# One signal per step from TensorE, one-hot tiles freed in two lots, later edge features and last rows moved in a four-layer GNN kernel

## The edit

In layer 1 TensorE raises one semaphore (`L0 steps`) per step, after the transposes of the step; everything that waited for a transpose, a count, an MLP product or a used one-hot tile there waits for it. The doubled steps go, and four steps of the MLP alone follow the 52 chunks; ScalarE takes its operations of a step in another order. In the other layers one-hot tiles are told as used in two lots (four and three of the seven). In layer 3 TensorE raises `hidden summed` once per chunk, and the edge features are turned two chunks ahead. In the last layer it raises one semaphore per group of chunks for the rows in and one or two for the rows out. Layer 2's multiplied chunks move from 1, 7, ... 49 to 3, 9, ... 51; the last layer has 23 of them in place of 22. Layer 3's last rows go to another tile, and their gathers no longer wait for pair 8 of each slot but for pair 1.

```diff
+MULTIPLIED = {0: list(range(7, NCH, 4)), 1: list(range(3, NCH, 6)), 2: [n * NCH // 19 for n in range(19)], 3: [n * (NCH - 1) // 22 for n in range(23)]}
 FETCHED = {layer: [c for c in range(NCH) if c not in some] for layer, some in MULTIPLIED.items()}
...
-DOUBLE = (37, 41, 45, 49)
-UNITS = {c: [c + sum(d < c for d in DOUBLE) + n for n in range(1 + (c in DOUBLE))] for c in range(NCH)}
+LOT = 4
...
-            return n if n > 0 else None
+            n = m * NU + u - len(onehot[layer])
+            return n // NU * 2 + (1 if n % NU < LOT else 2) if n >= 0 else None
...
+        l3_out_ends = [c for group in l3_groups for n, c in enumerate(group) if n >= 1 or len(group) == 1]
+        l3_out_of = {c: 1 + sum(1 for end_of in l3_out_ends if end_of < c) for c in range(NCH)}
+
         def n_last_rows(layer, part):
...
+        def stepped(c):
+
+            return S("L0 steps"), c + 1
+
+        def tile_free(m, u):
+
+            before, at_u = divmod(m * NU + u - len(onehot[0]), NU)
+            return stepped(multiplied_at(before, 1, at_u) + 1)
+
+        def multiplied_at(m, hf, u):
+
+            return MULTIPLIED[0][m] - (3, 2)[u >= LOT] - 2 * (hf == 0)
...
             for g, c in enumerate(FETCHED[2]):
                 if g >= 4:
                     read = FETCHED[2][g - 4]
-                    pool.wait_ge(S("hidden summed", read % 2), past(n_same(FETCHED[2], read)))
...
-                pool.wait_ge(S("L2 pair stored", slot), past(8, 32))
-            last_rows(2, agg, D)
+                pool.wait_ge(S("L2 pair stored", slot), past(1, 32))
+            last_rows(2, arena[:, 0:NV], D)
...
-            def l0_unit(u):
-
-                i, k = u // 2, u % 2
+            for c in range(NSTEP):
+                i, k = c // 2, c % 2
+                if c in FETCHED[0]:
+                    last = l0_in(c)
+                if COUNTED <= c < COUNTED + NB:
+                    l0_count(c)
+                l0_ends(c)
+                if 0 < c <= NCH:
+                    last = l0_out((c - 1) // 2, (c - 1) % 2)
                 if i >= 2:
-                    l0_norm_transpose(i - 2, k)
+                    last = l0_norm_transpose(i - 2, k)
+                last.then_inc(S("L0 steps"), 1)
                 if k == 0 and 1 <= i <= NIT:
                     l0_mlp2(i - 1)
                 if i < NIT:
                     l0_mlp1(i, k)
-
-            for c in range(NCH):
-                if c in FETCHED[0]:
-                    l0_in(c)
-                if COUNTED <= c < COUNTED + NB:
-                    l0_count(c)
-                l0_ends(c)
-                if c:
-                    l0_out((c - 1) // 2, (c - 1) % 2)
-                for u in UNITS[c]:
-                    l0_unit(u)
                 if c == 0:
                     pe.wait_ge(*stage("h0 split"))
                 l0_multiply_after(c)
-            l0_out(NIT - 1, 1)
             pe.wait_ge(S("evacuated", 1), n_evacuated(0, NIT))
...
-                    if hf == 1:
+                    if hf == 1 and u in (LOT - 1, NU - 1):
...
             def l2_chunk(c):
                 k = c % 2
-                if c + 1 < NCH:
-                    ea_transposes(c + 1)
                 pe.wait_ge(S("eaT copied", k), past(c // 2 + 1))
                 pe.wait_ge(S("hidden made", k), past(c // 2))
-                nc.tensor.matmul(P[:, 2 + k, :], W[:, W1B, :], eaT[k][:, :], start=True, stop=True) \
-                    .then_inc(S("ea product made", k), 1)
+                last = nc.tensor.matmul(P[:, 2 + k, :], W[:, W1B, :], eaT[k][:, :], start=True, stop=True)
                 if c in FETCHED[2]:
                     g = FETCHED[2].index(c)
                     pe.wait_ge(S("gathered", g % 4), n_gathered(2, g // 4 + 1, g % 4))
                     for j in range(J):
                         last = nc.tensor.matmul(P[:, 2 + k, j::J], pair(g % 2, g // 2 % 2, j), ident[:, :],
                                                 start=False, stop=True, skip_group_check=True)
-                    last.then_inc(S("hidden summed", k), 1)
+                if c + 2 < NCH:
+                    last = ea_transposes(c + 2)
+                last.then_inc(S("hidden summed", k), 1)
             pe.wait_ge(*stage("w1a split"))
-            ea_transposes(0)
+            for c in range(2):
+                ea_transposes(c).then_inc(S("hidden summed", c), 1)
             for m, c in enumerate(MULTIPLIED[2]):
                 multiply(2, m, 0, 4)
...
+                if c + 1 not in l3_in_of:
+                    last.then_inc(S("L3 rows in"), 1)
...
-                act.wait_ge(S("out transposed", k), n_out_transposed(layer, i + 1))
+                if layer == 0:
+                    act.wait_ge(*stepped(2 * i + k + 1))
+                else:
+                    act.wait_ge(S("L3 rows out"), l3_out_of[2 * i + k])
                 act.wait_ge(S("scan stored", k), n_scan_stored(layer, i))
...
             def squares2(i):
-                act.wait_ge(S("mlp2 made"), i + 1)
+                act.wait_ge(*stepped(2 * i + 3))
                 nc.scalar.activation(mlp2[i % 2], PF[:, 2 * CH:4 * CH], ACT.Square).then_inc(S("squares2 made"), 1)
             def gelu2(i, k):
                 n, slot = i // 2, i % 2
-                act.wait_ge(S("norm transposed"), 2 * i + k + 1)
+                act.wait_ge(*stepped(2 * i + k + 4))
                 if k == 0:
...
-            def l0_unit(u):
-
-                i, k = u // 2, u % 2
+            for c in range(NSTEP):
+                i, k = c // 2, c % 2
+                if 0 < c <= NCH:
+                    evacuate(0, (c - 1) // 2, (c - 1) % 2, 6)
+                if k and 1 <= i <= NIT:
+                    squares2(i - 1)
+                l0_first_quarters_after(c)
                 if i >= 2:
                     gelu2(i - 2, k)
+                l0_onehots_after(c)
                 if i < NIT:
                     gelu1(i, k)
-
-            for c in range(NCH):
-                for u in UNITS[c]:
-                    if u % 2 and 1 <= u // 2 <= NIT:
-                        squares2(u // 2 - 1)
-                if c:
-                    evacuate(0, (c - 1) // 2, (c - 1) % 2, 6)
-                l0_onehots_after(c)
-                for u in UNITS[c]:
-                    l0_unit(u)
-                l0_first_quarters_after(c)
-            evacuate(0, NIT - 1, 1, 6)
             def copy_channels(dst, need, done, part):
...
-                    copy_eaT(c + 1)
-                if c in FETCHED[2]:
-                    act.wait_ge(S("hidden summed", k), past(n_same(FETCHED[2], c)))
-                else:
-                    act.wait_ge(S("ea product made", k), past(i + 1))
+                act.wait_ge(*l2_done(c))
                 nc.scalar.activation(arena[:, at(i, k)], P[:, 2 + k, :], ACT.Identity, bias=cols[:, LB1:LB1 + 1]) \
                     .then_inc(S("hidden made", k), 1)
+                if c + 2 < NCH:
+                    copy_eaT(c + 2)
             copy_eaT(0)
+            copy_eaT(1)
             for m, c in enumerate(MULTIPLIED[2]):
                 if m >= 2:
...
-                    g = FETCHED[0].index(c)
-                    dve.wait_ge(S("in transposed", g % 2), n_in_transposed(0, g // 2 + 1))
+                    dve.wait_ge(*stepped(c))
                     made = P[:, 5, :]
                 dve.wait_ge(S("scanned", 1 - k), n_scanned(0, i + k))
-                dve.wait_ge(S("out transposed", k), n_out_transposed(0, i))
+                if c >= 2:
+                    dve.wait_ge(*stepped(c - 1))
                 v.tensor_tensor_scan(scanb[k][:, :], keep[:, at(i, k)], made,
...
-                    if u % 2 and 1 <= u // 2 <= NIT:
-                        norms2(u // 2 - 1)
+                if c % 2 and c // 2:
+                    norms2(c // 2 - 1)
                 l0_onehots_after(c)
                 l0_ends(c)
+            norms2(NIT - 1)
             for hf, (ne, nn) in zip(halves, ((B0, (NPAIR - 1) * 128 + NLAST), (HALF, (NPAIR - 1) * 128))):
...
-                       for layer, rows_in in ((0, last0), (2, agg[:, 0:NV]), (3, w1n_rows))}
+                       for layer, rows_in in ((0, last0), (2, arena[:, 0:NV]), (3, w1n_rows))}
...
```

More of the change, by code:

```diff
@@ L56 @@
 NQ = NIT // 2
+NSTEP = NCH + 4
 BLANK = range(NCH - 12, NCH)
@@ L61 @@
 NU = -(-NB // 4)
-MULTIPLIED = {0: list(range(7, NCH, 4)), 1: list(range(1, NCH - 1, 6)), 2: [n * NCH // 19 for n in range(19)], 3: [c for c in range(NCH) if c % 12 in (0, 2, 5, 7, 9)]}
+MULTIPLIED = {0: list(range(7, NCH, 4)), 1: list(range(3, NCH, 6)), 2: [n * NCH // 19 for n in range(19)], 3: [n * (NCH - 1) // 22 for n in range(23)]}
 FETCHED = {layer: [c for c in range(NCH) if c not in some] for layer, some in MULTIPLIED.items()}
@@ L98, in build @@
             "damp made": 1, "diff made": 1, "logits made": 1,
-            "ea product made": 1, "ea transposed": 1, "eaT copied": 1, "eu made": 1,
+            "eaT copied": 1, "eu made": 1,
```

(93 more changed lines are left out.)

4 lines of the change are left out of this document (removed).

## The computation

```python
h = relu(layernorm(x))                       # layer 1 (L0 in the code)
msg = h[src] * edge_weight[:, None]
mean = segment_sum(msg, dst, N) / maximum(deg, 1)[:, None]
x = x + h @ W_self.T + b_self + mean @ W_neigh.T + b_neigh

h = relu(layernorm(x))                       # layer 2 (L1)
d = gelu(layer_norm(edge_attr_3 @ Wd1 + bd1))      # the feature MLP
d = gelu(layer_norm(d @ Wd2 + bd2))
logits = (h @ W1)[dst] - (h @ W2)[src] + d
a = segment_softmax(logits, dst)
x = x + segment_sum(a * ((h @ W3)[src] + d), dst, N)

h = relu(layernorm(x))                       # layer 3 (L2)
msg = _mlp(concat([h[src], edge_attr_64]))
agg = segment_sum(msg, dst, N) / maximum(cnt, 1)[:, None]
x = x + _mlp(concat([h, agg]))

h = relu(layernorm(x))                       # last layer (L3)
x = x + segment_sum(h[src], dst, N)
```

## Baseline

| | |
|---|---|
| median of 3 runs (lowest) | 1962.37 us (1957.53 us) |
| profiled execution, its span | 1954.74 us, 1952.9 us |
| PE / DVE / ACT / POOL busy | 75% / 79% / 48% / 65% |
| chain that ended last: POOL, DVE, PE, issue | 31%, 26%, 20%, 16% |
| gathers of source rows (L723) | 1168, 980 ns each |
| granted TensorE clock, mean | 0.881 |

### One profiled run, no edit

One profiled execution on the slowest core, in us unless ns is written; L12 is line 12 of the kernel. 1 busy time (PEld: TensorE's weight loads), 2 busy tenths in 40 slices (PEclk: granted clock), 3 DMA queues, 4 the chain that ended last, 5 costly groups with the idle time before them and its releaser, 6 DMA issues.

```text
span 1952.9 us, 22511 instructions
## 1 busy us (share of the span) xinstructions
PE 1461.0 (75%) x6831; PEld 1167.8 (60%) x6831; DVE 1539.9 (79%) x2419; ACT 939.6 (48%) x1219; POOL 1273.7 (65%) x1304
## 2 busy tenths in 40 slices
PE   1088887978666777777774299999986539999993
PEld 0077776867554555555553177777765328887772
DVE  6978888767656889998996967777769668999994
ACT  1055554545248766777742144455438414444440
POOL 6877776766215777777776077777750717777776
PEclk9999998989867888898886599999996559999996
DMA  5537773433322665665555134344456413434433
GB/s 133 119 85 190 191 201 97 127 103 111 93 76 82 189 184 170 189 191 169 183 179 157 24 83 98 82 97 94 97 108 205 125 32 76 108 92 109 101 88 80
DMA packets 269791, 240.14 MB, mean 123 GB/s; under 512 B 146060, under 2 KB 215069, under 8 KB 269421
## 3 DMA queue, kind: packets, MB, share of 16 engines
q1 hardware_dynamic: 224189, 171.16, 30.4%
q0 software_dynamic: 41312, 53.83, 13.8%
q10 hardware_dynamic: 4176, 13.78, 1.8%
HBM read 126.46 MB, written 112.17 MB: 122 GB/s over the span
## 4 chain that ended last, share of the span: by engine, by line
POOL 31%; DVE 26%; PE 20%; issue 16%; DMA 3%; ACT 3%; DVEq 0%; POOLq 0%; ACTq 0%; SPq 0%
POOL gathered L723 30%; PE psum L944 6%; DVE spare L1867 3%; PE psum L1119 3%; PE psum L898 2%; PE psum L1066 2%; POOL arena L775 2%; DVE scan_ring L2216 2%; DVE spare L2216 1%; DVE arena L2067 1%; DVE arena L2084 1%; DMA gathered<-table,idx 1%; DVE scan_ring L1851 1%; DVE rs L1828 1%; PE psum L1021 1%
## 5 line engine op out<-in xcount | busy, mean ns | idle before, releaser
L723 POOL DMA_INDIRECT gathered<-table,idx x1168 | 1145.2, 980 | 543.4 <-issue 357.6
L1867 DVE COPY_PREDICATED spare<-spare,psum 64x512 f32<-64x512 uint8 x372 | 273.8, 736 | 151.2 <-ACT spare L1524 108.6
L1119 PE MATMUL psum<-rounded 128*128 128x512 f32 x1144 | 272.9, 395 | 19.8 <-DVEq L1916 19.8
L1119 PEld LDWEIGHTS psum<-rounded 128*128 128x128 f32 x1144 | 213.1, 189 | 63.2 <-DVEq L1916 20.2
L1524 ACT ACTIVATE spare<-psum 64x512 f32<-64x512 f32 x82 | 48.4, 590 | 297.8 <-PE psum L1119 297.3
L1879 DVE TENSOR_SCALAR_CACHE_REDUCE rounded<-spare,rowcol 128x1024 fp32r<-128x1024 uint16 x144 | 177.6, 1267 | 0.1
L775 POOL DMA_INDIRECT arena<-scan,rowidx x75 | 84.9, 1132 | 116.5 <-DMA scan<-ostage 94.8
L944 PE MATMUL psum<-rounded 128*128 128x512 f32 x444 | 122.4, 424 | 8.5 <-DVE spare L1867 8.5
L1119 PE MATMUL psum<-rounded_keep 128*128 128x512 f32 x456 | 122.0, 417 | 0.0
L1248 ACT ACTIVATE ostage<-psum 128x512 f32<-128x512 f32 x104 | 60.4, 596 | 113.3 <-PE psum L927 93.3
L944 PEld LDWEIGHTS psum<-rounded 128*128 128x128 f32 x444 | 88.1, 201 | 31.2 <-DVE spare L1867 12.8
(11 more groups left out here) (344 smaller groups left out, 3274.9 us busy)
## 6 DMA issues: line engine op xcount, KB each, us to landing
scan<-ostage SPq DMA_DIRECT2D x130, 256.0 KB, 2.3
scan<-arena SPq DMA_DIRECT2D x52, 512.0 KB, 4.4
gathered<-table,idx POOLq DMA_INDIRECT x1168
spare<-src_row SPq DMA_DIRECT2D x124, 128.0 KB, 3.7
d_mlp<-arena ACTq DMA_DIRECT2D x26, 512.0 KB
arena<-d_mlp SPq DMA_DIRECT2D x52, 256.0 KB, 3.0
maxima<-arena SPq DMA_DIRECT2D x52, 256.0 KB, 3.4
ea<-in_edge_attr SPq DMA_DIRECT2D x104, 128.0 KB
```

The source lines that it names most:

```text
L723: pool.indirect_dma_start(out=out[:, j, hf, :], out_offset=None, in_=tab[layer], in_offset=bass.IndirectOffsetOnAxis(ap=idx[:, j, hf * NCH ...
L1119: last = nc.tensor.matmul(P[:, bank + t, :], parts[layer][n][:, b:b + 2, :].rearrange("p b d -> p (b d)"), tile(layer, m, u)[:, hf * CH:(h ...
L1867: picked = v.copy_predicated(rows[m % 2][halves[hf], :], quarter[m % 2][halves[hf], q - 1, :], P[halves[q % 2], banks[q // 2], :])
```

## Timing with the edit

The edit cost 6.0% of the run time.

The changed kernel took 2,071.08 us (median of 9 runs, 2,065.4 to 2,081.92) against 1,953.2 us (median of 10); the ratio is 1.0604, interval 1.0579 to 1.063. One of the ten runs before took 2,927.7 us; the ratio is that of the fast runs. Its profiled execution spans 2,069.8 us, 116.9 us more than the one before.

A forecast was written before the change was run, and what follows sets the result against it. Bounds: layer 1 by its TensorE, VectorE and ScalarE loop, layer 3 by gathers, the last layer with TensorE 96% busy. 25 - 5 + 8 - 10 + 5 = 23, first term halved: about 10 over 1,960, so 1,970 us, range 1,940 to 2,000.

The forecast's parts named there:

- Layer 3 is paced by gathers beside a TensorE busy 98%: no change: Layer 3: gathers, one per 1.26 us, set the pace beside a nearly full TensorE, so the change costs nothing there.
- Later signals in layer 1 cost 25 us, the doubled steps give 5 back: Layer 1 loop: scans wait for later transposes, 1 us per pair over 26 pairs; dropping four doubled steps returns some 5.
- The feature MLP then trails the last scan: 8 us: End of layer 1: the feature MLP finishes after the last scan, about 8 us more before layer 2.
- One-hot lots and fewer tells save TensorE nothing: Multiplications: half of one takes 6.16 us without tells inside and 6.17 us with them, so no TensorE time is saved.
- The last rows' earlier gathers are worth 10 us: End of layer 3: last rows may be fetched earlier, so VectorE's wait of 10.15 us shrinks, worth 10 us.
- The last layer loses 5 us: Last layer, 23 multiplied chunks for 22: TensorE's added products against 10 us less of gathers, in sum 5 us slower.
- Moving layer 2's multiplied chunks: nothing: Layer 2: moving which chunks are multiplied was claimed to change the time by nothing.
- first term: Layer 1's later signals, about 25 us; called the least certain term and halved in the forecast.

## Looking back

### Why the prediction was wrong

The kernel became 6.0% slower (interval 5.8 to 6.3%), 1,953.2 to 2,071.08 us; forecast was 1,970 us with at most 2,000. **The main cause: layer 3 transposes its edge features two chunks ahead, so TensorE wants each load one chunk sooner, while the load stands in SyncE's queue behind a load of quarter masks that waits for VectorE's pick.** In 5 of 17 waits a row load that waits for a one-hot tile, written after that pick, stands between the two. With only SyncE's order in layer 3 changed, the features ahead of both loads, the kernel took 1,966.55 us: 104.5 us came back. With the lead alone put into the kernel before, it took 2,050.21 us, 4.9% more. With layer 3's chunks as before and all the rest of the change, 1,966.14 us.

- **"Layer 3 is paced by gathers beside a TensorE busy 98%: no change."** This step failed: the term of layer 3's chunks, set at nothing, was 104 us. Both rates were read rightly, but a stretch in which the two are full is one in which no wait can be hidden. The forecast asked only whether work is added, and none is: 1,564 matmuls before and after. It did not ask when the data of a moved instruction arrive. The chunks took 439.6 us in place of 335.6. Of the 104 us, 77 are TensorE's waits for the features, 17 of up to 5.5 us, and 27 are the same matmuls at a mean granted clock of 0.92 in place of 0.99 (busy 356.87 against 329.80 us).
- The wait could have been worked out from the trace of before. Near 1,210 us the features were issued at 1,211.62, behind the quarter load at 1,210.45, and read at 1,216.97. One chunk sooner is about 1,211, before they were even issued, and such a load lands a median 3.6 us after its issue. After the change they were issued at 1,211.87, wanted from 1,210.5 and read at 1,215.55, 5.08 us late.
- SyncE's quarter loads in layer 3 waited 155.9 us for the pick before and 274.1 us after (17 waits each), and the loads behind them waited along. On this the Trainium skill, "DMA: Bandwidth & Descriptors", in the section "Anatomy of one DMA", says that a semaphore wait happens on the issuing sequencer before dispatch. The traces agree.
- The clock followed the waits: 0.99 of full clock where TensorE was 98% busy, 0.92 and 0.93 in the two kernels with the waits, 0.99 again once the waits were gone. In the 6 us from 1,216 us on, right behind the wait of 5.08 us, it was 0.77, and in the same 6 us of the kernel before 1.00. On this the Trainium skill, "TensorE: Matmul & The Clock Gate", in the section "What's actually happening", says that the array's clock has two levels, 1.2 and 2.4 GHz, and is at the lower one after TensorE has been idle. The traces agree in direction.
- **"Later signals in layer 1 cost 25 us, the doubled steps give 5 back."** The mechanism was right: a scan starts when the norm transposes are done (at 259.67 us, where they end at 259.63), and TensorE's wait for VectorE's norms in the loop grew from 20.2 to 32.4 us. The size was off: the loop from first to last scan grew by 6.9 us, not 20. Over its first eleven pairs of steps a step of the same kind moved from 107.19 and 283.28 us to 108.10 and 298.42, 1.3 us more per pair, 14 us in all, near the 1 us forecast. The forecast did not name TensorE's wait for VectorE's counts, which grew from 6.2 to 19.3 us. The rest of the loop, without the doubled steps, was 7 us shorter than before, and TensorE's busy time in it fell by 8.3 us, work that now follows the loop. That this gives back the 7 us is likely; no run took it apart.
- **"The feature MLP then trails the last scan: 8 us."** Too small: the distance from the last scan to the product with the self weights grew by 20.1 us. The four trailing steps run in series, with waits of 4.50 and 5.60 us of TensorE for VectorE's norms. Of it 6.5 us came back before layer 2's first scan, so 13.6 are left.
- **"One-hot lots and fewer tells save TensorE nothing."** The traces bear it out: half a multiplication of the last layer takes 6.16 to 6.20 us after the change and 6.16 and 6.17 us, without and with tells (increments of a semaphore) inside, before, and layer 3 took 334.7 us with one signal per chunk and 336.0 us with three. The lots were not tried alone.
- **"The last rows' earlier gathers are worth 10 us."** Right: VectorE's wait went from 10.15 to 1.42 us, and the stretch is 8.7 us shorter.
- **"The last layer loses 5 us."** From its first product to the end it gained 1.4 us. The last scan's transposes started 9.8 us later after the first product (331.2 against 321.4 us), near the 11.8 us of added products; but the last gathers of final rows came 11 us sooner behind them (9.3 us in place of 20.5). In both kernels GpSimd issues its last gathers back to back to the end: it begins with the final rows 310.1 us after the first product before, 309.1 us after. So GpSimd and not TensorE set the end, and TensorE's added products were not on the path that ended last; no run varied the number of multiplied chunks alone.
- **"Moving layer 2's multiplied chunks: nothing."** Its scans took 1.6 us more.

Without layer 3's chunks the forecast was a sum of 23 us, or 10 with its first term halved; the trace has 13, and the run with layer 3's chunks as before 0.3 to 0.7%, 6 to 13 us. That the rest comes out so near is in part luck: layer 1's loop was put 13 us too high, or 1 us after the halving, the MLP behind it 6 us too low and the last layer 6 us too high. The one large miss is the term set at nothing.

### What to carry to other kernels

When a consumer is moved ahead, look up in the trace when its data were issued and landed, not only how long it takes, and follow the producer's queue back to whatever stands in front of it: a load that waits for a late reader holds all loads behind it. Put loads with a near reader ahead of loads that wait for a far one; here that order was worth 104 us and cost nothing that the times show. A stretch with two engines full has no slack, so "no work added" is no argument that it will not move.

### What the runs showed of the hardware that was not expected

The idle time came at a price of its own. Seventeen waits of 2.7 to 5.5 us left the same 1,564 matmuls of layer 3 busy for 357 us in place of 330 us, both in the changed kernel (granted clock 0.92) and in the kernel before with the lead alone (0.93). Each us of TensorE's wait cost about 1.35 us of the layer: 104 us for 77.4 in the one, 97 us for 71.2 in the other.

The four transposes that had been waited for show it one by one. Without a wait they take 0.60 us. In the changed kernel they took 1.04 to 1.12 us after the twelve waits of 4.96 to 5.46 us, and 0.66 us after the five of 2.71 to 3.21 us. The length of the wait alone does not decide it: with the lead alone in the kernel before, they took 1.11 us after a wait of 3.04 us and 0.66 us after waits of 4.42 and 4.54 us.
